# Token lists of the experts: formed on chip in all 128 partitions, indices two steps earlier

## The chip, the cores and the metric

The kernel runs on one core of a Trainium2 chip. The metric is the device time of one execution in microseconds (us); three runs of the kernel before gave a median of 2524.62 us (2524.09 to 2528.15).

## The reference, cut to what matters

A mixer layer is followed by a mixture of experts. Per token, `xn` is the normalised row; the router gives 16 logits; each of the 16 experts takes the 512 tokens with its largest logits (of 8192), and writes back a gated sum:

```python
logits = xn @ router_weight.T + router_bias
probs = jax.nn.softmax(logits, axis=-1)
_, idx = jax.lax.top_k(logits.T, top_k)              # 16 experts x 512 tokens
xe = xn[idx]
h = gelu(einsum('ecd,efd->ecf', xe, fc1_weight) + fc1_bias[:, None, :])
y = einsum('ecf,edf->ecd', h, fc2_weight) + fc2_bias[:, None, :]
contrib = (y * take_along_axis(probs.T, idx, axis=1)[:, :, None]).reshape(-1, d)
output = zeros((n_tokens, d)).at[idx.reshape(-1)].add(contrib)   # then divided by the gates' sum
```

## The kernel before, in words

The program has four stages: `prepare`, `mixer`, `choose` (which tokens each expert takes) and `experts`. The change touches only `experts` (from line 1242).

Expert e is worked on in 16 steps f of 128 hidden units. In step f TensorE runs `up(e, f)` (12 matmuls from the turned token tile `e_xet`, line 1346) and then `down(e, f - 1)` (12 matmuls from `e_hr`, the same line). ScalarE applies the Gelu and makes the rounded half of `e_hr`; VectorE makes the other half (`hidden_tail`, line 1475), turns the weights of step f + 3 in 32x32 blocks (lines 1458 and 1462) and makes the second halves of the weights of step f + 2 (lines 1468 and 1470). The order on each engine is written out by hand. The eight pairs of experts are a first pair, a loop of six and a last pair, so that experts 2 to 13 lie in a loop of two experts per round.

Beside this, the tokens of expert e + 1 are made ready during expert e:

- VectorE: one-hot tiles for e + 2 in steps 6 to 9 (lines 1499 to 1509); for e + 1, `list_blocks` in step 1 and `list_of` in step 2.
- TensorE: `make_list(e + 1)` in step 1 multiplies the one-hot tiles to a list of token numbers, a high and a low half, as four diagonal blocks. `fold_list` (line 1381) in step 2 folds the blocks by a constant matrix `fold`. The list then stands in 32 partitions of 16 numbers each.
- VectorE: `list_of` copies it out of PSUM (line 1520) and joins the halves to token numbers (line 1523).
- SP: `turn_list` writes the 2 KB list to the DRAM tensor `lists` (line 1314), waits until it is there, and reads it back eight times: four times as `idx_n` (line 1320; 16 numbers for each of the 128 partitions, the same in each group of 32) and four times as `idx` (line 1321; another order, four numbers for each partition). SP does this behind the loads of the third quarter of the weights, and only then comes to the loads of the last quarter.
- VectorE: `index` in step 5 waits for the eight loads and makes `idx_part = 4 * idx_n + part_no` (line 1482).
- GpSimd (POOL): `write_acc(e - 1)`, `rows_of(e)` (with `idx`), `scalars(e - 1)`, then `fetch(e + 1)`: 16 indirect DMAs that gather token quarters of `xn` into `e_xe` (line 1657), then `add_x1(e - 1)` (line 1713), the four adds of which each wait for ScalarE's `normalise`, steps 8 to 11.
- VectorE: `turn_tokens(e + 1)` in steps 11 to 14 turns `e_xe` (line 1488), the first of them behind a wait for all 16 gathers and ahead of the step's `hidden_tail`; `token_tails` (line 1493) follows in the same step.

For expert 0 there is nothing to lie beside: one-hot, list, indices, gathers and turning run one after another ahead of the first matmul.

Of the kernel before, what the change touches and what calls it, by code (L numbers as in the profile page):

```python
# [22 lines left out]
BF16 = mybir.dt.bfloat16  # L23
F16 = mybir.dt.float16
I32 = mybir.dt.int32
U32 = mybir.dt.uint32
# [5 lines left out]
P = 128  # L32
# [8 lines left out]
DT = D // P  # L41
# [92 lines left out]
class Core:  # L134


    def __init__(self, nc, ctx):
# [12 lines left out]
        self.xn = nc.dram_tensor("xn", [N, D], F32)  # L150
        self.lists = nc.dram_tensor("lists", [E, CAP], U32)
        self.rows = nc.dram_tensor("rows", [N, 2, PART], F32)
# [1089 lines left out]
def experts(nc, c, fc1_weight, fc2_weight, fc2_bias, of):  # L1242
    with ExitStack() as ctx:
# [21 lines left out]
        idx = sb("e_idx", [P, 2, CT], U32)  # L1265
        idx_n = sb("e_idx_n", [P, 2, NT], U32)
        idx_part = sb("e_idx_part", [P, 2, NT], U32)
# [4 lines left out]
        TG = P // HI  # L1272
        fold = sb("e_fold", [P, HI], BF16)
        blocks_out = sb("e_blocks_out", [P, 2 * LO], BF16)
        lst = sb("e_lst", [HI, 2, LO])
        lst_u = sb("e_lst_u", [HI, LO], U32)
        names = ("started w1_in0 w1_in1 w2_in0 w2_in1 b2_in0 b2_in1 w_turned w1_head w1_tail w2_head w2_tail "
                 "h_done h_ready h_head h_tail y_done y_read hot_eq hot list_done list_copied list_ready list_out idx_in0 idx_in1 idx_ready "
                 "xe_in xe_turned xe_head xe_tail rows_in gate_ready gate_summed biased_acc idx_kept acc_out moments stats scaled "
                 "normed summed given e_pool_own").split()  # L1280
        (started, w1_in0, w1_in1, w2_in0, w2_in1, b2_in0, b2_in1, w_turned, w1_head, w1_tail, w2_head, w2_tail,
         h_done, h_ready, h_head, h_tail, y_done, y_read, hot_eq, hot, list_done, list_copied, list_ready, list_out, idx_in0, idx_in1, idx_ready,
         xe_in, xe_turned, xe_head, xe_tail, rows_in, gate_ready, gate_summed, biased_acc, idx_kept, acc_out, moments, stats, scaled,
         normed, summed, given, pool_own) = sems(
            nc, ctx, *["e_" + n for n in names])
        w1_in, w2_in, b2_in, idx_in = [w1_in0, w1_in1], [w2_in0, w2_in1], [b2_in0, b2_in1], [idx_in0, idx_in1]
        w1v = fc1_weight.rearrange("e (q n b) (i d) -> e q i b n d", q=4, b=BLK, i=DT)
# [3 lines left out]
        half_rows = c.rows.ap().rearrange("n h d -> (n h) d")  # L1291
        listv = c.lists.ap().rearrange("e (h l) -> e h l", l=LO)
        idxv = c.lists.ap().rearrange("e (b t r) -> e r b t", b=BLK, r=DT)
        idx_nv = c.lists.ap().rearrange("e (b n) -> e b n", b=BLK)
        xn_parts = c.xn.ap().rearrange("n (i d) -> (n i) d", i=DT)
        LIST_AT, INDEXED, GATHERED = 1, 5, 11
        HOT_AT = 6
# [11 lines left out]
        @block.sync  # L1309
        def _(sp):  # L1310
            def turn_list(e, j):

                need(sp, list_ready, e + 1, started)
                sp.dma_start(listv[e], lst_u[:]).then_inc(list_out, 16)
                need(sp, idx_kept, e - 1, started)
                sp.wait_ge(started, 1)
                need(sp, list_out, 16 * (e + 1), started)
                for r in range(DT):
                    rows = slice(BLK * r, BLK * (r + 1))
                    sp.dma_start(idx_n[rows, j], idx_nv[e]).then_inc(idx_in[j], 16)  # L1320
                    sp.dma_start(idx[rows, j], idxv[e, r], allow_slow_non_contiguous=True).then_inc(idx_in[j], 16)  # L1321

            def pair(i):
                for j in range(2):
                    e = 2 * i + j
                    need(sp, y_read, CT * (e - 1))
                    sp.dma_start(b2[:, j], b2v[e]).then_inc(b2_in[j], 16)
                    for q in range(4):
                        n = 4 * e + q
                        need(sp, w_turned, Q * (n - 1))  # L1330
                        for part in range(DT):
                            rows = slice(BLK * part, BLK * (part + 1))
                            sp.dma_start(w1n[rows, q % 2], w1v[e, q, part]).then_inc(w1_in[q % 2], 16)  # L1333
                            sp.dma_start(w2n[rows, q % 2], w2v[e, q, part]).then_inc(w2_in[q % 2], 16)  # L1334
                        if first(e) and q == 0:
                            turn_list(0, 0)
                        if q == 2 and not final(e):
                            turn_list(e + 1, 1 - j)
            peeled(sp, PAIRS, pair)

        @block.tensor
        def _(pe):
# [36 lines left out]
            def fold_list(e):  # L1379
                pe.wait_ge(list_copied, 2 * e + 1)  # L1380
                pe.matmul(c.bank[6][0:HI, 0:2 * LO], fold[:], blocks_out[:], start=True, stop=True).then_inc(list_done, 1)

# [67 lines left out]
        def _(dve):  # L1450
# [25 lines left out]

            def index(e, i, j):

                if first(e):
                    dve.wait_ge(started, 1 + DT)  # L1480
                need(dve, idx_in[j], 16 * 2 * DT * (i + 1), started)
                dve.tensor_scalar(idx_part[:, j], idx_n[:, j], float(DT), part_no[:, 0:1], ALU.mult, ALU.add).then_inc(idx_ready, 1)

            def turn_tokens(e, d):
# [33 lines left out]
            def list_of(e):  # L1518
                dve.wait_ge(list_done, 2 * (e + 1))
                dve.tensor_copy(lst[:].rearrange("h a l -> h (a l)"), c.bank[6][0:HI, 0:2 * LO]).then_inc(list_copied, 1)  # L1520
                dve.wait_ge(list_copied, 2 * (e + 1))
                need(dve, list_out, 16 * e)
                dve.scalar_tensor_tensor(lst_u[:], lst[:, 0], float(P), lst[:, 1], ALU.mult, ALU.add).then_inc(list_ready, 1)

# [52 lines left out]
            with nc.allow_low_precision(reason="ones and zeros"):  # L1577
                dve.tensor_reduce(fold[:], c.ident[:].rearrange("p (t h) -> p h t", t=TG), AX_X, ALU.add)
            for k in range(4):
                one_hot(0, k)  # L1580
            list_blocks(0)
            list_of(0)
            turn_weights(0, 0)
            turn_weights(0, 1)
            index(0, 0, 0)
            weight_tails(0, 0)
# [10 lines left out]
            def pair(i):  # L1597
                for j in range(2):
                    e = 2 * i + j
                    for f in range(FT):  # L1600
# [11 lines left out]
                        if not final(e):  # L1612
                            if f == LIST_AT:
                                list_blocks(e + 1)
                            if f == LIST_AT + 1:
                                list_of(e + 1)
                            if f == INDEXED:
                                index(e + 1, i + j, 1 - j)
                        if not first(e) and f in (1, 2):
# [21 lines left out]
        def _(pool):  # L1641
# [8 lines left out]

            def fetch(e, i, j):

# [75 lines left out]

            fetch(0, 0, 0)

            def pair(i):
                for j in range(2):
# [6 lines left out]
                    if not final(e):  # L1739
                        fetch(e + 1, i + j, 1 - j)  # L1740
                    if not first(e):
# [31 lines left out]
```

## Time and profile before

| | |
|---|---|
| median of 3 runs | 2524.62 us |
| the profiled execution | 2522.79 us, of which the span of the trace is 2521.0 us |
| TensorE (PE) matmul busy | 2256.9 us, 90% of the span |
| VectorE (DVE) busy | 1734.3 us, 69% |
| GpSimd (POOL) busy | 1123.9 us, 45% |
| ScalarE (ACT) busy | 1003.2 us, 40% |
| mean granted clock of TensorE | 0.954 of full speed |

The trace has the time of every instruction and, where an engine was idle ahead of it, what ended that idle time; "issue" is a wait for nothing that the trace shows. Busy shares are means over all stages; the matmuls of the experts fill the time from 1031.52 us to about 2501 us of the span.

### The profile page before, as it was taken

To read this page: it belongs to the slowest core of one execution; us is meant where nothing else is said; L and a number is where in the kernel's file an instruction comes from. 1 tells how busy PE (TensorE), PEld (TensorE's weight loads), DVE (VectorE), ACT (ScalarE), POOL (GpSimd) and SP (SyncE) were. 2 spreads that over 40 slices of the span, in tenths; PEclk is the share of its full clock that TensorE was granted. 3 is DMA by queue.
4 is the path that set the end of the run, shared out by engine and by line. 5 is a ranking of instruction groups with operands and counts; after the bars stand their busy time and mean duration, and the time that the engine had idled before them with its cause. 6 is when DMAs were issued, how large, how long until landed. Compare 5 with 4: busy or idle time off the path is not lost.

```text
span 2521.0 us, 35167 instructions
## 1 busy us (share of the span) xinstructions
PE 2256.9 (90%) x10455; PEld 1791.7 (71%) x10455; DVE 1734.3 (69%) x3117; ACT 1003.2 (40%) x1669; POOL 1123.9 (45%) x1263
## 2 busy tenths in 40 slices
PE   7988999999999500699999999999999999999996
PEld 3487777777777400588877777777777777877885
DVE  6574565565655486477877787787778678777774
ACT  4563323223232200344444445444444444445443
POOL 5611546455464421335355355445445445535523
PEclk9999999999999755799999999999999999999998
DMA  8975444454442203667877777777777877867870
GB/s 291 327 252 205 159 153 171 150 185 163 162 174 74 96 9 65 120 124 157 165 160 143 151 169 136 150 167 139 154 155 138 157 152 143 158 147 146 178 157 34
DMA packets 393436, 386.46 MB, mean 153 GB/s; under 512 B 47632, under 2 KB 313888, under 8 KB 387136
## 3 DMA queue, kind: packets, MB, share of 16 engines
q1 hardware_dynamic: 362960, 298.73, 51.7%
q0 software_dynamic: 27328, 84.41, 11.2%
q8 instruction: 88, 1.44, 0.3%
q10 hardware_dynamic: 2992, 1.32, 0.2%
q14 instruction: 68, 0.56, 0.1%
HBM read 265.21 MB, written 119.16 MB: 152 GB/s over the span
## 4 chain that ended last, share of the span: by engine, by line
PE 33%; issue 7%; POOL 7%; DMA 5%; DVE 4%; SPq 3%; ACT 1%; POOLq 0%; DVEq 0%; ACTq 0%
PE bank L1346 33%; POOL e_xe L1657 7%; DMA lists<-e_lst_u 3%; DMA e_xe<-xn,e_idx_part 2%; SPq L1334 1%; SPq L1333 1%; DVE e_hr L1475 1%; SPq L1320 1%; SPq L1321 1%; DMA e_idx<-lists 1%; DVE e_w L1468 1%; PE bank L1374 0%; DVE e_xet L1493 0%; DVE e_w1t L1458 0%; DVE e_w2t L1462 0%
## 5 line engine op out<-in xcount | busy, mean ns | idle before, releaser
L1346 PE MATMUL bank<-e_xet,e_w 128*128 128x512 f32 x3072 | 742.5, 392 | 60.2 <-DVE e_xet L1493 45.7
L1346 PE MATMUL bank<-e_w,e_hr 128*128 128x512 f32 x3072 | 747.4, 393 | 23.2 <-DVE e_hr L1475 23.2
L1346 PEld LDWEIGHTS bank<-e_xet,e_w 128*128 128x128 f32 x3072 | 581.3, 189 | 183.8 <-issue 62.3
L1346 PEld LDWEIGHTS bank<-e_w,e_hr 128*128 128x128 f32 x3072 | 575.6, 189 | 151.3 <-DVE e_hr L1475 32.1
L1657 POOL DMA_INDIRECT e_xe<-xn,e_idx_part x256 | 351.2, 1372 | 335.9 <-issue 295.8
L1414 ACT ACTIVATE e_h<-bank,b 128x512 f32<-128x512 f32 x256 | 176.0, 688 | 665.2 <-issue 404.8
L776 PE MATMUL bank<-m_xt,w_in 128*128 128x512 f32 x1536 | 373.8, 399 | 6.1 <-DVE m_xt L959 6.1
L1475 DVE TENSOR_TENSOR e_hr<-e_h,e_hr 128x512 fp32r<-128x512 f32 x256 | 181.9, 711 | 259.4 <-ACT e_hr L1416 259.0
L776 PEld LDWEIGHTS bank<-m_xt,w_in 128*128 128x128 f32 x1536 | 288.2, 189 | 74.0 <-DVE m_xt L959 6.3
L1407 ACT CAST e_w<-e_w1t 128x512 fp32r<-128x512 f32 x256 | 158.2, 618 | 160.0 <-DVE e_w2t L1462 160.0
L1468 DVE TENSOR_TENSOR e_w<-e_w1t,e_w 128x512 fp32r<-128x512 f32 x256 | 197.8, 772 | 1.8
L776 PE MATMUL bank<-w_out,m_yr 128*128 128x512 f32 x768 | 189.5, 403 | 2.4 <-DVE m_yr L1015 2.2
L1458 DVE STREAM_TRANSPOSE e_w1t<-e_w1n 128x512 uint32<-128x512 uint32 x256 | 179.6, 702 | 7.1 <-DMA e_w2n<-in_L_ffn_fc_weight_dram 7.1
L1676 POOL DMA_INDIRECT rows<-e_both,e_idx_acc x60 | 60.3, 1005 | 265.2 <-DVE e_both L1540 252.2
L1470 DVE TENSOR_TENSOR e_w<-e_w2t,e_w 128x512 fp32r<-128x512 f32 x256 | 176.4, 689 | 0.0
L776 PEld LDWEIGHTS bank<-w_out,m_yr 128*128 128x128 f32 x768 | 143.3, 190 | 43.8 <-DVE m_yr L1015 10.5
L1462 DVE STREAM_TRANSPOSE e_w2t<-e_w2n 128x512 uint32<-128x512 uint32 x256 | 170.7, 667 | 0.0
L1416 ACT CAST e_hr<-e_h 128x512 fp32r<-128x512 f32 x256 | 159.0, 621 | 8.1
L1408 ACT CAST e_w<-e_w2t 128x512 fp32r<-128x512 f32 x256 | 157.8, 616 | 0.0
L865 ACT ACTIVATE m_v<-m_v,m_small 128x512 f32<-128x512 f32 x64 | 47.0, 805 | 239.7 <-POOL m_small L915 239.7
L912 POOL TENSOR_SCALAR m_small<-m_mv 128x4 f32<-128x4 f32 x16 | 3.2, 198 | 264.1 <-DVE m_mv L1037 264.1
L973 DVE BATCH_NORM_STATS2 m_six<-m_v 128x6 f32<-128x512 f32 x64 | 44.4, 694 | 96.9 <-POOL m_v L918 96.9
(246 smaller groups left out, 2509.1 us busy)
## 6 DMA issues: line engine op xcount, KB each, us to landing
e_w1n<-in_L_ffn_fc_weight_dram SPq DMA_DIRECT2D x256, 256.0 KB, 7.0
e_w2n<-in_L_ffn_fc_weight_dram SPq DMA_DIRECT2D x256, 256.0 KB, 8.0
raw<-decay SPq DMA_DIRECT2D x16, 1088.0 KB, 6.4
rows<-m_zero SPq DMA_DIRECT2D x16, 1056.0 KB, 5.4
xg<-in_L_attn_x_dram SPq DMA_DIRECT2D x16, 1024.0 KB, 7.2
x_turned<-at_in SPq DMA_DIRECT2D x16, 1024.0 KB, 4.9
at_in<-x_turned SPq DMA_DIRECT2D x16, 1024.0 KB, 5.3
m_xg<-in_L_attn_x_dram SPq DMA_DIRECT2D x16, 1024.0 KB, 7.4
```

The costliest lines, as they stand in the source:

```text
L776: ins = pe.matmul(bank, w, m, start=first_mm and n == 0, stop=last_mm and n == len(ops) - 1)
L1346: ins = pe.matmul(bank, w, m, start=first_mm and n == 0, stop=last_mm and n == len(ops) - 1)
L1407: act.copy(w1[0][:, f % 4], w1t[:, f % 2]).then_inc(w1_head, 1)
L1408: act.copy(w2[0][:, f % 4], w2t[:, f % 2]).then_inc(w2_head, 1)
L1414: act.activation(h[:, f % 2], c.bank[4 + f % 2][:], ACT.Gelu, bias=c.b1[:, e, f:f + 1]).then_inc(h_ready, 1)
L1416: act.copy(hr[0][:, f % 2], h[:, f % 2]).then_inc(h_head, 1)
L1458: dve.transpose(blocks_turned(w1t[:, f % 2]).bitcast(U32), w1n[:, q % 2].rearrange("p (i k) d -> p k i d", k=Q)[:, k].rearrange("p i (c a) ...
L1462: dve.transpose(w2t[:, f % 2].rearrange("p (n b) -> p n b", b=BLK).bitcast(U32), w2n[:, q % 2, :, k * BLK:(k + 1) * BLK].bitcast(U32)).the ...
L1468: dve.tensor_tensor(w1[1][:, f % 4], w1t[:, f % 2], f32(w1[0][:, f % 4]), ALU.subtract).then_inc(w1_tail, 1)
L1470: dve.tensor_tensor(w2[1][:, f % 4], w2t[:, f % 2], f32(w2[0][:, f % 4]), ALU.subtract).then_inc(w2_tail, 1)
L1475: dve.tensor_tensor(hr[1][:, f % 2], h[:, f % 2], f32(hr[0][:, f % 2]), ALU.subtract).then_inc(h_tail, 1)
L1657: pool.indirect_dma_start(out=xe[:, n], out_offset=None, in_=xn_parts, in_offset=at, bounds_check=DT * N - 1).then_inc(xe_in, 16)
```

## The change

The fold matrix is repeated four times, so that the fold's matmul leaves the same list in each of the four groups of 32 partitions, and the list is copied from PSUM in 128 partitions. From there VectorE makes both index tiles itself: `idx` by four instructions, one for each group of 32 partitions, and `idx_part` by two. The DRAM tensor `lists`, its write, its eight reads, the semaphores for them and SP's `turn_list` are gone. The step of `index` in expert e becomes 3 in place of 5; for expert 0 it stands right behind `list_of(0)`, ahead of the first weights to be turned.

```diff
@@ experts: tiles
-        idx_n = sb("e_idx_n", [P, 2, NT], U32)
-        fold = sb("e_fold", [P, HI], BF16)
+        fold = sb("e_fold", [P, DT, HI], BF16)
-        lst = sb("e_lst", [HI, 2, LO])
-        lst_u = sb("e_lst_u", [HI, LO], U32)
+        lst = sb("e_lst", [P, 2, LO])
+        low = sb("e_low", [P, LO])
-        LIST_AT, INDEXED, GATHERED = 1, 5, 11
+        LIST_AT, INDEXED, GATHERED = 1, 3, 11
@@ SP
-            def turn_list(e, j):
...
-                        if first(e) and q == 0:
-                            turn_list(0, 0)
-                        if q == 2 and not final(e):
-                            turn_list(e + 1, 1 - j)
@@ TensorE
-                pe.matmul(c.bank[6][0:HI, 0:2 * LO], fold[:], blocks_out[:], start=True, stop=True).then_inc(list_done, 1)
+                pe.matmul(c.bank[6][:, 0:2 * LO], fold[:].rearrange("p i h -> p (i h)"), blocks_out[:], start=True, stop=True).then_inc(list_done, 1)
@@ VectorE
-            def index(e, i, j):
-
-                if first(e):
-                    dve.wait_ge(started, 1 + DT)
-                need(dve, idx_in[j], 16 * 2 * DT * (i + 1), started)
-                dve.tensor_scalar(idx_part[:, j], idx_n[:, j], float(DT), part_no[:, 0:1], ALU.mult, ALU.add).then_inc(idx_ready, 1)
             def list_of(e):
                 dve.wait_ge(list_done, 2 * (e + 1))
-                dve.tensor_copy(lst[:].rearrange("h a l -> h (a l)"), c.bank[6][0:HI, 0:2 * LO]).then_inc(list_copied, 1)
+                dve.tensor_copy(lst[:].rearrange("p a l -> p (a l)"), c.bank[6][:, 0:2 * LO]).then_inc(list_copied, 1)
+
+            def index(e, j):
+
+                if first(e):
+                    dve.wait_ge(started, 1 + DT)
                 dve.wait_ge(list_copied, 2 * (e + 1))
-                need(dve, list_out, 16 * e)
-                dve.scalar_tensor_tensor(lst_u[:], lst[:, 0], float(P), lst[:, 1], ALU.mult, ALU.add).then_inc(list_ready, 1)
+                for r in range(DT):
+                    rows = slice(BLK * r, BLK * (r + 1))
+                    dve.scalar_tensor_tensor(idx[rows, j], lst[rows, 0].rearrange("p (t r) -> p r t", r=DT)[:, r], float(P),
+                                             lst[rows, 1].rearrange("p (t r) -> p r t", r=DT)[:, r], ALU.mult, ALU.add)
+                dve.tensor_scalar(low[:], lst[:, 1], float(DT), part_no[:, 0:1], ALU.mult, ALU.add).then_inc(low_ready, 1)
+                dve.wait_ge(low_ready, e + 1)
+                dve.scalar_tensor_tensor(idx_part[:, j], lst[:, 0], float(DT * P), low[:], ALU.mult, ALU.add).then_inc(idx_ready, 1)
...
-                dve.tensor_reduce(fold[:], c.ident[:].rearrange("p (t h) -> p h t", t=TG), AX_X, ALU.add)
+                for r in range(DT):
+                    dve.tensor_reduce(fold[:, r], c.ident[:].rearrange("p (t h) -> p h t", t=TG), AX_X, ALU.add)
             for k in range(4):
                 one_hot(0, k)
             list_blocks(0)
             list_of(0)
+            index(0, 0)
             turn_weights(0, 0)
             turn_weights(0, 1)
-            index(0, 0, 0)
             weight_tails(0, 0)
...
                             if f == INDEXED:
-                                index(e + 1, i + j, 1 - j)
+                                index(e + 1, 1 - j)
```

## Rows read from the trace of the kernel before

**Rows 1.** Busy time by stretch, experts 1, 3, 9, 14: length, engines, granted clock, DMA

```profile
1121.45:1210.53 89.08, 88.75 (x403) 72.81 (x401) 71.22 (x121) 43.65 (x72) 43.91 (x42) 1.00 0.78 158
1302.69:1396.64 93.95, 90.51 (x402) 73.81 (x401) 72.76 (x123) 43.28 (x72) 46.02 (x43) 0.98 0.75 150
1860.07:1955.66 95.59, 88.87 (x402) 72.62 (x401) 73.51 (x123) 43.69 (x72) 47.11 (x45) 1.00 0.76 150
2325.97:2414.38 88.41, 88.41 (x402) 72.90 (x401) 66.34 (x117) 43.36 (x72) 39.11 (x42) 1.00 0.80 159
```

**Rows 2.** Waits of TensorE, whole span: total us, times, longest us

```profile
PE bank L1346 <- DVE e_xet L1493: 45.7, 1, 45.7
PE bank L1346 <- DVE e_hr L1475: 23.2, 16, 3.1
PE bank L1346 <- issue: 14.5, 5, 3.9
```

**Rows 3.** Timeline of TensorE: first matmuls of experts 4, 12, 14 (start, us, [idle before])

```profile
1396.64 5.75 PE L1346 MATMUL bank<-e_xet,e_w 128*128 128x512 f32 x24 [1.64 <-issue]
...
2143.23 7.36 PE L1346 MATMUL bank<-e_xet,e_w 128*128 128x512 f32 x24 [3.94 <-issue]
...
2325.97 5.60 PE L1346 MATMUL bank<-e_xet,e_w 128*128 128x512 f32 x24
```

**Rows 4.** Timeline of all engines in expert 9, steps 3 to 5 and 11

```profile
1881.73 0.18 POOL L1699 COPY e_small<-e_small 128x4 f32<-128x4 f32 x1
1881.92 0.67 DVE L1462 STREAM_TRANSPOSE e_w2t<-e_w2n 128x512 uint32<-128x512 uint32 x1
1884.91 0.69 DVE L1475 TENSOR_TENSOR e_hr<-e_h,e_hr 128x512 fp32r<-128x512 f32 x1 [2.33 <-ACT e_hr L1416]
...
1895.73 0.23 DVE L1482 TENSOR_SCALAR e_idx_part<-e_idx_n,e_part_no 128x16 uint32<-128x16 uint32 x1 [2.27 <-DMA e_idx<-lists]
1896.98 1.19 POOL L1657 DMA_INDIRECT e_xe<-xn,e_idx_part  x1 [15.07 <-issue]
...
1923.80 1.01 POOL L1657 DMA_INDIRECT e_xe<-xn,e_idx_part  x1 [0.30 <-issue]
1927.72 0.71 DVE L1488 STREAM_TRANSPOSE e_xt<-e_xe 128x512 uint32<-128x512 uint32 x1 [5.76 <-DMA e_xe<-xn,e_idx_part]
1930.00 3.01 PE L1346 MATMUL bank<-e_w,e_hr 128*128 128x512 f32 x12 [3.12 <-DVE e_hr L1475]
```

**Rows 5.** Timeline of all engines ahead of expert 0

```profile
977.47 0.37 DVE L1578 TENSOR_REDUCE e_fold<-ident 128x32 bf16<-128x128 f32 x1 [0.54 <-PEq L1048]
...
985.90 0.18 DVE L1520 COPY e_lst<-bank 32x32 f32<-32x32 f32 x1 [0.30 <-PE bank L1381]
...
997.68 0.57 SPq L1321 DMA_DIRECT2D e_idx<-lists  x1
...
999.73 0.23 DVE L1482 TENSOR_SCALAR e_idx_part<-e_idx_n,e_part_no 128x16 uint32<-128x16 uint32 x1 [3.91 <-DMA e_idx<-lists]
...
1001.02 1.34 POOL L1657 DMA_INDIRECT e_xe<-xn,e_idx_part  x1 [22.86 <-issue]
...
1031.52 7.03 PE L1346 MATMUL bank<-e_xet,e_w 128*128 128x512 f32 x24 [45.66 <-DVE e_xet L1493]
```

**Rows 6.** Timeline of VectorE: four small instructions in four partition groups, and in one

```profile
984.81 0.79 DVE L1515 CAST e_blocks_out<-bank 32x32 bf16<-32x32 f32 x4 [1.98 <-PE bank L1374]
...
2344.18 0.38 DVE L1557 BATCH_NORM_AGGREGATE e_mv<-e_six 128x2 f32<-128x6 f32 x4
```

**Rows 7.** Timeline of GpSimd in expert 14: first and last of 16 gathers

```profile
2361.73 1.19 POOL L1657 DMA_INDIRECT e_xe<-xn,e_idx_part  x1 [14.41 <-issue]
...
2382.38 1.01 POOL L1657 DMA_INDIRECT e_xe<-xn,e_idx_part  x1 [0.30 <-issue]
```

**Rows 8.** Timeline in expert 3, step 12: a VectorE subtraction beside a GpSimd add

```profile
1375.75 2.07 DVE L1468 TENSOR_TENSOR e_w<-e_w1t,e_w 128x512 fp32r<-128x512 f32 x1
...
1375.95 1.30 POOL L1713 TENSOR_TENSOR e_done<-e_done,e_both 128x512 f32<-128x512 f32 x1
```

More of the change, by code:

```diff
@@ L150, in __init__ @@
         self.xn = nc.dram_tensor("xn", [N, D], F32)
-        self.lists = nc.dram_tensor("lists", [E, CAP], U32)
         self.rows = nc.dram_tensor("rows", [N, 2, PART], F32)
@@ L1272, in experts @@
         TG = P // HI
-        fold = sb("e_fold", [P, HI], BF16)
+        fold = sb("e_fold", [P, DT, HI], BF16)
         blocks_out = sb("e_blocks_out", [P, 2 * LO], BF16)
-        lst = sb("e_lst", [HI, 2, LO])
-        lst_u = sb("e_lst_u", [HI, LO], U32)
+        lst = sb("e_lst", [P, 2, LO])
+        low = sb("e_low", [P, LO])
         names = ("started w1_in0 w1_in1 w2_in0 w2_in1 b2_in0 b2_in1 w_turned w1_head w1_tail w2_head w2_tail "
-                 "h_done h_ready h_head h_tail y_done y_read hot_eq hot list_done list_copied list_ready list_out idx_in0 idx_in1 idx_ready "
+                 "h_done h_ready h_head h_tail y_done y_read hot_eq hot list_done list_copied low_ready idx_ready "
                  "xe_in xe_turned xe_head xe_tail rows_in gate_ready gate_summed biased_acc idx_kept acc_out moments stats scaled "
@@ L1281, in experts @@
         (started, w1_in0, w1_in1, w2_in0, w2_in1, b2_in0, b2_in1, w_turned, w1_head, w1_tail, w2_head, w2_tail,
-         h_done, h_ready, h_head, h_tail, y_done, y_read, hot_eq, hot, list_done, list_copied, list_ready, list_out, idx_in0, idx_in1, idx_ready,
+         h_done, h_ready, h_head, h_tail, y_done, y_read, hot_eq, hot, list_done, list_copied, low_ready, idx_ready,
          xe_in, xe_turned, xe_head, xe_tail, rows_in, gate_ready, gate_summed, biased_acc, idx_kept, acc_out, moments, stats, scaled,
@@ L1285, in experts @@
             nc, ctx, *["e_" + n for n in names])
-        w1_in, w2_in, b2_in, idx_in = [w1_in0, w1_in1], [w2_in0, w2_in1], [b2_in0, b2_in1], [idx_in0, idx_in1]
+        w1_in, w2_in, b2_in = [w1_in0, w1_in1], [w2_in0, w2_in1], [b2_in0, b2_in1]
         w1v = fc1_weight.rearrange("e (q n b) (i d) -> e q i b n d", q=4, b=BLK, i=DT)
@@ L1291, in experts @@
         half_rows = c.rows.ap().rearrange("n h d -> (n h) d")
-        listv = c.lists.ap().rearrange("e (h l) -> e h l", l=LO)
-        idxv = c.lists.ap().rearrange("e (b t r) -> e r b t", b=BLK, r=DT)
-        idx_nv = c.lists.ap().rearrange("e (b n) -> e b n", b=BLK)
         xn_parts = c.xn.ap().rearrange("n (i d) -> (n i) d", i=DT)
-        LIST_AT, INDEXED, GATHERED = 1, 5, 11
+        LIST_AT, INDEXED, GATHERED = 1, 3, 11
         HOT_AT = 6
@@ L1310, in _ @@
         def _(sp):
-            def turn_list(e, j):
[L1313 to L1321, printed above, removed]
             def pair(i):
@@ L1649, in _, with fetch @@
             sm = lambda k: small[:, k, :]
-            def fetch(e, i, j):
+            def fetch(e, j):
                 need(pool, idx_ready, e + 1, started)
@@ L1727, in last_scalars @@
                 pool.wait_ge(given, 16 * CT * E)
-            fetch(0, 0, 0)
+            fetch(0, 0)
             def pair(i):
@@ L1739, in pair @@
                     if not final(e):
-                        fetch(e + 1, i + j, 1 - j)
+                        fetch(e + 1, 1 - j)
                     if not first(e):
```

## The prediction

> **What bounds the kernel now.** I read the busy shares first, then the granted clock and busy time expert by expert [rows 1], then TensorE's waits [rows 2], and last the timeline around each wait. TensorE is the bound of the experts. Expert 14 shows what an expert costs with nothing late: 88.41 us, all of them busy, clock 1.00, while it too makes a list and fetches tokens for the next expert. Experts 3 and 9 take 93.95 and 95.59 us with the same instructions [rows 1]. So the question is what the difference consists of.
>
> From the start of expert 1 (1121.45) to that of expert 14 (2325.97) there are 1204.5 us for 13 experts; 13 x 88.41 is 1149.3. So 55.2 us are lost there, of two kinds.
>
> First, at the loop's five turns TensorE stands still with no releaser: 14.5 us in five waits [rows 2]. The first 24 matmuls behind such a wait then take between 5.75 us (experts 4 and 8) and 7.34 to 7.36 us (experts 6, 10, 12), against 5.60 where no wait went ahead [rows 3]: together 5.6 us. This kind is 20.1 us.
>
> Second, the rest, 35 us: TensorE waits for the second half of `e_hr`, because VectorE stood waiting for the gathers one step too long. In expert 9 the index instruction ends at 1895.96, the 16 gathers are issued from 1896.98 to 1924.81, VectorE reaches the first token transpose 5.76 us ahead of 1927.72, so at about 1921.96, waits there, makes `e_hr` after it, and TensorE has lost 3.12 us by 1930.00 [rows 4]. The waits themselves add up to 23.2 us in 16 [rows 2]; the remainder is matmuls at the lower clock behind them, seen in a clock of 0.98 and 90.51 us busy for work that takes 88.41 [rows 1].
>
> Ahead of expert 0 everything is in series: the list is copied at 985.90, goes out and back through memory, the index is made at 999.73, the first gather starts at 1001.02 and the first matmul at 1031.52 [rows 5].
>
> **The change, part by part.**
>
> *Expert 0.* From the list's copy to the first gather is now 1001.02 - 985.90 = 15.1 us [rows 5]. After the change this holds the copy (0.18), four instructions in four partition groups, two on 128x16, and the delay to GpSimd. Four small instructions in four groups took 0.79 us, four in one place 0.38 [rows 6]; I take the upper, 0.8. An index instruction is 0.23, twice with a wait between, 0.5; from its end to the first gather went 1.06 us [rows 5]. Sum 0.2 + 0.8 + 0.5 + 1.1 = 2.6, gain 12.5 us. Against it stand three more reductions for the fold matrix, 0.37 each [rows 5], on the same chain: 1.1 us. Net 11.4 us. From first gather to first matmul the work is the same, 30.5 us; this time more of it runs beside the weight loads, which SP now issues without a stop. Bounds: gathers undisturbed as in expert 14, 20.65 us between the starts of the first and last [rows 7], would give 1 to 2 us more; eight of them stretched to twice their 1.0 us would take back 8.
>
> The Trainium skill, page "VectorE: DVE Perf Modes", section "Two Vector instructions with no wait between them", says that an instruction whose operands start in another group of 32 partitions than those of the one before is held until that one has finished. The 0.79 against 0.38 us of [rows 6] agree with it, though the first also reads PSUM. With the held price the sum is the one above, without it 0.4 us smaller for expert 0.
>
> *Experts 1 to 13: the wait goes.* The index moves from step 5 to step 3 of VectorE's order. In expert 9 step 3 ends there at 1882.59 and VectorE is then idle for 2.33 us until the next `e_hr` half [rows 4]; the index of 1.3 us fits in, ends at about 1883.9, and GpSimd, which finished its scalars at 1881.91 and has idled 15.07 us since [rows 4], starts gathering at about 1885.0 in place of 1896.98: 12 us earlier. With the 27.8 us of gathers that it had, the last is issued by 1912.9; from there to the transpose went 2.9 us [rows 4], so the tokens are in at about 1916, 6 us ahead of the 1921.96 at which VectorE asks. The wait is gone in every expert if the longest, 5.76 us, is; what is late next is nothing on this path, and expert 14 shows the state without it. Gain 35 us. Floor: none of it, if the landing doesn't move; ceiling 35.
>
> *VectorE's work.* Two small instructions and the index wait (2.27 us in expert 9) leave steps 2 and 5, six small ones enter step 3: 1.3 us under 2.33 us of idle time [rows 4]. I cost this at nothing. If the cover were gone it is 1.3 us x 15 experts = 20 us; the gain side is 0.
>
> *SP.* Nine DMAs and two waits per expert leave its order between the third and the last quarter of the weights; the last quarter can be issued as soon as its buffer is free, and lies beside the gathers as before. No engine asks for it earlier than it did. Nothing.
>
> *TensorE.* The fold has the same 32 moving columns, with 128 stationary ones: nothing, at most one more small matmul time in each expert. *GpSimd* then starts its adds earlier, but they wait for ScalarE's steps 8 to 11 and end no earlier than the last of these.
>
> *The loop's turns* hang on nothing that the trace shows. The five range from 1.64 + 0.15 to 3.94 + 1.76 us [rows 3]; I leave them at 20.1. All at the lower end would give 11 more, all at the upper end take 8.5.
>
> Sum: 11.4 + 35 = 46.4 us. The profiled execution took 2522.79 us, so 2476.4; it lies 1.83 us under the median of 2524.62, and from that the forecast is 2478.2.
>
> **Rivals.**
>
> *A: the gathers start earlier and land hardly earlier.* They would be stretched by the one-hot steps and the loads of two weight quarters. For it: in expert 9 they took 27.8 us [rows 4] where expert 14, without one-hot steps, took 21.7 [rows 7]. Against: they already had both beside them, and fewer of the 16 now meet the one-hot steps. With no landing moved only expert 0's gain remains: 2524.6 - 11.4 = 2513; with half of the waits left, 2496.
>
> *B: GpSimd's adds fall on VectorE's full steps.* Beside an add of 1.30 us a VectorE subtraction took 2.07 us [rows 8], where the one of [rows 4] took 0.69. Four adds per expert now come in steps 9 to 11 rather than 11 and 12. At 1.4 us lost twice in each of 13 experts, uncovered, 36 us: 2515; with half covered, 2497. Against it: expert 14's gathers end 57.4 us into it [rows 7], so its adds begin in step 10 already, and it loses nothing [rows 1]. The Trainium skill, page "SBUF — State Buffer", section "Who interferes with whom", has a VectorE instruction with two SBUF inputs contend with a GpSimd one that reads SBUF; [rows 8] agree.
>
> *C, slower: the index overruns step 3.* VectorE's cover there is 2.33 us [rows 4]. If the six instructions and their wait took 2.33 + t, TensorE would lose up to t in each of 15 experts; from t = 46.4 / 15 = 3.1 us on, that is 5.4 us in all or 0.9 per instruction, the change is slower. At 1.0 us each, t is 3.7, and the time 2534. Against: no small VectorE instruction read here takes over 0.25 us.
>
> *D: the wait was not the index's.* GpSimd could be kept from fetching by its own order: then the earlier index changes nothing from expert 1 on, and it is 2513 again. Against: it idled 15.07 us ahead of the first gather [rows 4].
>
> **How the numbers follow.** The forecast has 0.75. A has 0.11, B 0.07, C 0.03, D 0.02, and 0.02 goes to turns of the loop that are all short. The range goes down by the 11 us of these, to 2467, and up by half of A or B, to 2498. Differences under 0.2%, 5 us, can't be told from none: faster 0.94, the same 0.03 (parts of A and B at their worst with a dear expert 0), slower 0.03 (C).
>
> **What would show it.** In the changed kernel's trace: the first gather of expert 0 within 3 us of the list's copy, and the first matmul at about 1020; the gathers of each later expert starting some 25 us into it in place of 36; no wait of VectorE for the gathers but the one ahead of expert 0; TensorE's waits for `e_hr` near 0 in place of 23.2; experts of 88.4 us save at the five turns, whose waits stay at 14.5. The forecast is wrong if waits for `e_hr` stay (A), if they move to steps 9 to 11 beside GpSimd's adds (B), or to step 4 behind the index (C).

## The result, and the profile after

The kernel after takes 2459.53 us in the median of four runs (2459.02 to 2460.77), the kernel before 2524.36 us in four runs on the same chip. The ratio is 0.9743, with a 95% interval of 0.973 to 0.9757: 64.8 us are gone where 46.4 were forecast, and the time lies 7.5 us under the lower end of the range. The profiled execution took 2459.34 us, its span fell from 2521.0 to 2457.6 us, by 63.4.

First the experts. Columns as in [rows 1]; these are experts 3, 9 and 14:

```profile
...
1287.29:1376.38 89.09, 88.35 (x402) 72.61 (x401) 72.16 (x126) 43.11 (x72) 41.84 (x42) 1.00 0.79 158
1819.58:1908.84 89.26, 88.35 (x403) 72.64 (x401) 71.45 (x126) 43.12 (x72) 40.00 (x43) 1.00 0.79 158
2262.75:2350.93 88.18, 88.18 (x402) 72.79 (x401) 65.62 (x121) 43.11 (x72) 38.66 (x42) 1.00 0.79 159
```

Expert 3 fell from 93.95 to 89.09 us and expert 9 from 95.59 to 89.26: every expert is now almost an undisturbed one. But expert 14, which lost nothing before either, is shorter too, by 0.23 us.

The waits say what is left (engine, line, what was waited for: total us, times, longest us; line 1325 answers to 1346 of before, 1460 to 1488):

```profile
PE bank L1325 <- issue: 3.9, 5, 0.9
...
DVE e_xt L1460 <- DMA e_xe<-xn,e_idx_part: 10.4, 1, 10.4
```

Against [rows 2], the 16 waits for `e_hr` are gone without a trace: VectorE waits for gathers once, ahead of expert 0, where it waited 16 times before (78.3 us, 16.9 of them ahead of expert 0). That was forecast. The first row here was not: the five waits at the loop's turns, with no releaser, are 3.9 us in place of 14.5, and none is over 0.9.

The 63.4 us of the span, by the starts of the experts:

| where | before | after | gain | forecast |
|---|---|---|---|---|
| up to the first matmul of expert 0 | 1031.52 | 1021.25 | 10.3 | 11.4 |
| experts 1 to 13, waits for gathers | 35 | 0 | 35 | 35 |
| experts 1 to 13, the loop's turns | 20.1 | 5.4 | 14.7 | 0 |
| experts 1 to 13, 0.23 us of each | 3.0 | 0 | 3.0 | 0 |
| experts 0 and 14, the tail | | | 0.4 | 0 |

Experts 1 to 13 took 1204.5 us and take 1151.8 (1110.92 to 2262.75); 13 x 88.18 is 1146.3, so 5.4 or 5.5 us are left at the turns. What the turns gave is what the forecast missed.

Step 3 of expert 9, all engines (start us, us, engine, line, instruction, [idle before it <- what ended it]), and the last gather, the first of GpSimd's adds and VectorE's first token transpose:

```profile
1841.79 0.62 DVE L1501 SCALAR_TENSOR_TENSOR e_idx<-e_lst 32x4 uint32<-32x4 f32 x4
...
1842.70 0.17 DVE L1505 SCALAR_TENSOR_TENSOR e_idx_part<-e_lst,e_low 128x16 uint32<-128x16 f32 x1
1843.89 1.19 POOL L1640 DMA_INDIRECT e_xe<-xn,e_idx_part  x1 [3.06 <-issue]
1844.19 0.69 DVE L1454 TENSOR_TENSOR e_hr<-e_h,e_hr 128x512 fp32r<-128x512 f32 x1 [1.32 <-ACT e_hr L1395]
...
1865.92 1.01 POOL L1640 DMA_INDIRECT e_xe<-xn,e_idx_part  x1 [0.31 <-issue]
1867.86 1.29 POOL L1696 TENSOR_TENSOR e_done<-e_done,e_both 128x512 f32<-128x512 f32 x1 [0.93 <-ACT e_done L1401]
...
1881.15 0.70 DVE L1460 STREAM_TRANSPOSE e_xt<-e_xe 128x512 uint32<-128x512 uint32 x1
```

Against [rows 4]: the six index instructions are under way from 1841.79 to 1842.87, 1.08 us, and VectorE still idles 1.32 us behind them, so they are wholly covered. The first gather starts 24.3 us into the expert (36.9 before). The last ends at 1866.93, 47.3 us into it, 14 us before VectorE asks for the tokens.

Ahead of expert 0, answering to [rows 5]:

```profile
977.64 1.20 DVE L1561 TENSOR_REDUCE e_fold<-ident 128x32 bf16<-128x128 f32 x4 [0.54 <-PEq L1047]
...
986.90 0.19 DVE L1492 COPY e_lst<-bank 128x32 f32<-128x32 f32 x1 [0.30 <-PE bank L1360]
...
989.39 1.33 POOL L1640 DMA_INDIRECT e_xe<-xn,e_idx_part  x1 [11.06 <-issue]
...
999.70 2.25 DVE L1471 TENSOR_TENSOR e_hot_hi<-pos_hi,iota_hi 128x2048 bf16<-128x2048 bf16 x1
999.75 3.08 POOL L1640 DMA_INDIRECT e_xe<-xn,e_idx_part  x1 [0.30 <-issue]
...
1021.25 1.19 PE L1325 MATMUL bank<-e_xet,e_w 128*128 128x512 f32 x2 [34.38 <-DVE e_xet L1465]
```

From the copy to the first gather it is 2.49 us, where 15.1 stood.

Last, a turn of the loop, from expert 9 to 10: SP's last weight load ahead of TensorE's turn (it belongs to expert 10's second quarter), TensorE's last matmuls of the round, and its first behind the turn. Before:

```profile
1943.44 1.16 SPq L1334 DMA_DIRECT2D e_w2n<-in_L_ffn_fc_weight_dram  x1
...
1946.45 5.60 PE L1346 MATMUL bank<-e_w,e_hr 128*128 128x512 f32 x24
1955.66 1.82 PE L1346 MATMUL bank<-e_xet,e_w 128*128 128x512 f32 x4 [3.61 <-issue]
```

After:

```profile
1895.81 1.00 SPq L1317 DMA_DIRECT2D e_w2n<-in_L_ffn_fc_weight_dram  x1
...
1902.33 5.60 PE L1325 MATMUL bank<-e_w,e_hr 128*128 128x512 f32 x24
1908.84 3.48 PE L1325 MATMUL bank<-e_xet,e_w 128*128 128x512 f32 x14 [0.91 <-issue]
```

SP's last load is issued 7.5 us ahead of TensorE's last matmul of the round before (1944.60 to 1952.05), and 11.1 us ahead of it after (1896.81 to 1907.93). The DMA engines are therefore busy until about 1951 before, 1 us ahead of the end, and until about 1903.3 after, 4.6 us ahead: in the stretches below (us, engines' busy time, clock, DMA share, GB/s) the share drops from 1.14 to 0.02 in the microsecond that ends at 1952.00. Before:

```profile
1950.00:1951.00 1.00, 1.00 (x7) 0.81 (x6) 1.00 (x3) 0.00 (x0) 0.00 (x0) 1.00 1.14 151
1951.00:1952.00 1.00, 1.00 (x5) 0.55 (x3) 1.00 (x5) 0.00 (x0) 0.00 (x0) 1.00 0.02 4
```

After:

```profile
1902.00:1903.00 1.00, 1.00 (x6) 0.81 (x5) 0.34 (x1) 0.34 (x1) 0.00 (x0) 1.00 1.25 178
1903.00:1904.00 1.00, 1.00 (x6) 0.83 (x5) 0.00 (x0) 0.97 (x3) 0.00 (x0) 1.00 0.30 45
```

### The profile page after: what moved, and what is told of

Read it like the earlier page. It is cut to its first block, busy times and chain, and to the rows that moved or that the text cites. A ratio compares the mean times of both kernels' runs of the same rounds, so it can differ in the third digit from the quotient of the medians.

```text
span 2457.6 us, 34837 instructions
## 1 busy us (share of the span) xinstructions
PE 2238.7 (91%) x10455; PEld 1785.8 (73%) x10455; DVE 1718.1 (70%) x3184; ACT 997.5 (41%) x1669; POOL 1069.5 (44%) x1263
## 3 DMA queue, kind: packets, MB, share of 16 engines
q10 hardware_dynamic: 2992, 1.32, 0.2%
## 4 chain that ended last, share of the span: by engine, by line
PE 57%; DVE 1%; issue 1%; POOL 1%; DMA 0%; ACT 0%; POOLq 0%; DVEq 0%
PE bank L1325 57%; PE bank L1353 1%; POOL e_xe L1640 1%; POOL out_dram L1688 0%; DVE e_both L1522 0%; DVE e_six L1548 0%; DMA e_xe<-xn,e_idx_part 0%; DVE e_hot_hi L1471 0%; DVE e_xet L1465 0%; DVE e_xt L1460 0%; DVE e_done L1557 0%; DVE e_done L1554 0%; ACT e_xet L1406 0%; DVE e_hot_tok L1478 0%; DVE e_fold L1561 0%
## 5 line engine op out<-in xcount | busy, mean ns | idle before, releaser
L1325 PE MATMUL bank<-e_w,e_hr 128*128 128x512 f32 x3072 | 738.7, 390 | 0.0
L1640 POOL DMA_INDIRECT e_xe<-xn,e_idx_part x256 | 299.9, 1171 | 156.3 <-issue 128.4
L1447 DVE TENSOR_TENSOR e_w<-e_w1t,e_w 128x512 fp32r<-128x512 f32 x256 | 175.4, 685 | 1.8
L1696 POOL TENSOR_TENSOR e_done<-e_done,e_both 128x512 f32<-128x512 f32 x60 | 77.4, 1291 | 139.9 <-ACT e_done L1401 139.8
```

What stands on the lines that cost most here:

```text
L1325: ins = pe.matmul(bank, w, m, start=first_mm and n == 0, stop=last_mm and n == len(ops) - 1)
L1447: dve.tensor_tensor(w1[1][:, f % 4], w1t[:, f % 2], f32(w1[0][:, f % 4]), ALU.subtract).then_inc(w1_tail, 1)
L1640: pool.indirect_dma_start(out=xe[:, n], out_offset=None, in_=xn_parts, in_offset=at, bounds_check=DT * N - 1).then_inc(xe_in, 16)
```

## The experiments

The theory to test, T: TensorE's wait at a turn follows the loads of the next expert's second quarter. SP issues them when VectorE has turned the weights that they replace (the semaphore `w_turned`); VectorE turned them late because it stood waiting for gathers; so the loads ran up to the turn. Its rival, P: the wait goes with what SP no longer does, nine DMAs and two waits in each expert. Further runs take the two halves of the change apart and test the two small terms.

**1. The list on the chip, the indices still in step 5** (the kernel after, one part undone).

```diff
-        LIST_AT, INDEXED, GATHERED = 1, 3, 11
+        LIST_AT, INDEXED, GATHERED = 1, 5, 11
```

> The changed kernel with the index back in step 5; the lists still stay on chip. Theory T (TensorE's wait at the loop's turn ends when the next expert's second quarter of weights has come in, and that quarter was late because VectorE stood waiting for the gathers in step 11): the gathers start some 35 us into an expert (36 to 37 before, 24.3 after), VectorE's wait for them comes back at 3 to 4 us, TensorE's waits for e_hr at some 10 us in all, and the turns' waits at 6 to 10 us in place of 3.9: 2475 to 2485 us. Theory P (the turns' waits go with SP's nine DMAs and two waits per expert, whatever VectorE does): the same return of the e_hr waits, but the turns stay at 3.9 us: 2470 to 2475 us.

Measured: 2504.29 us (2502.37 to 2506.09), ratio 0.9919 (0.9903 to 0.9936). Both theories missed the time: more of the waits for gathers came back than either had said (22.6 us for `e_hr`, where both said some 10). Its waits, columns as above:

```profile
PE bank L1325 <- DVE e_hr L1454: 22.6, 14, 1.8
...
PE bank L1325 <- issue: 10.6, 5, 2.9
...
DVE e_xt L1460 <- DMA e_xe<-xn,e_idx_part: 67.5, 16, 10.3
```

In expert 9 (from 1849.03) the gathers start 35.2 us into it, 1.7 earlier than before, take 28.0 us and end 63.2 us into it (64.7 before): the way through memory was mostly hidden behind VectorE's own steps, and it is the step that sets when GpSimd starts. So the halves are worth about 19 us (the list on the chip: 10 ahead of expert 0, 3 in the list step, the rest at the turns) and 45 us (the earlier step). The turns wait 10.6 us, between those of before (14.5) and after (3.9): P had said 3.9, T 6 to 10. The table behind run 8 comes back to it.

**2. The second quarter's loads later by themselves** (the kernel after; the loads wait for one more step's weights to be turned).

```diff
-                        need(sp, w_turned, Q * (n - 1))
+                        need(sp, w_turned, Q * (n - 1) + (1 if q == 1 and not first(e) else 0))
```

> The changed kernel; only SP waits for one more turned weight step (some 5.4 us) ahead of the loads of an expert's second quarter of weights, except in expert 0. Nothing else moves, and the quarter is still in before VectorE asks for it. Theory T: the five waits at the loop's turns come back, to 3 to 6 us each, with 1.7 us of slow matmuls behind each: 20 to 35 us more than the changed kernel, 2480 to 2495 us. Theory P: the turns stay at 3.9 us in all and the time at 2459.5.

Measured: 2485.58 us (2482.15 to 2487.0), ratio 0.9845 (0.9829 to 0.9862). SP's last load is issued 5.5 us ahead of the end of expert 9's last matmul (1918.19 to 1923.64), VectorE waits for no gathers behind those of expert 0, SP has the short order of the kernel after, and the turns are dearer than before (20.1 us for 14.5). Its wait at the turns:

```profile
PE bank L1325 <- issue: 20.1, 5, 4.4
```

And its timeline at the turn from expert 9 to 10:

```profile
1917.01 1.18 SPq L1317 DMA_DIRECT2D e_w2n<-in_L_ffn_fc_weight_dram  x1
1918.04 5.60 PE L1325 MATMUL bank<-e_w,e_hr 128*128 128x512 f32 x24
1927.81 2.50 PE L1325 MATMUL bank<-e_xet,e_w 128*128 128x512 f32 x5 [4.17 <-issue]
```

Experts 1 to 13 take 1177.4 us in place of 1151.8: 16.2 in the waits, the other 9 in slower matmuls behind them. T holds, P falls: late loads alone bring the waits back.

**3. VectorE asks for the tokens one step later, lists through memory** (the kernel before).

```diff
-        LIST_AT, INDEXED, GATHERED = 1, 5, 11
+        LIST_AT, INDEXED, GATHERED = 1, 5, 12
```

> The kernel before, lists through memory and index in step 5, with the turning of the gathered tokens in steps 12 to 15 in place of 11 to 14: the gathers get one step more. Theory T: VectorE's waits for the gathers fall below 0.5 us, the e_hr waits go, SP's loads of the second quarter come some 6 us earlier, and the turns fall to about 1 us each: 2524 - 35 - 14 = 2475 us. Theory P: the e_hr waits go and the turns stay at 14.5 us: 2489 us.

Measured: 2479.05 us (2477.59 to 2482.75), ratio 0.982 (0.9803 to 0.9836). One number changed in the kernel before gives 44 us (from 2523.32 in the runs beside it). Its waits:

```profile
PE bank L1346 <- issue: 7.5, 5, 2.1
...
DVE e_xt L1488 <- DMA e_xe<-xn,e_idx_part: 22.9, 6, 16.9
```

The waits for `e_hr` are gone, VectorE's waits but the first fell from 61.4 to 6.0 us, and with SP's full order the turns fell from 14.5 to 7.5 us. That is T once more, from the other side, though three of the five turns still wait 1.55 to 2.11 us where T had said about 1.

**4. SP's work put back, with nothing behind it** (the kernel after, with nine DMAs that nobody reads and the wait for the list).

```diff
+                        if first(e) and q == 0:
+                            unused(0, 0)
+                        if q == 2 and not final(e):
+                            unused(e + 1, 1 - j)
```

> The changed kernel with SP's work put back and unused: at the old place SP waits until the list is there, then issues nine DMAs of the old shapes (from the bias of the second layer into tiles that no one reads). Theory T: the turns stay at about 1 us each and the time within 2 us of 2459.5, but for expert 0, whose loads of the second quarter go out later. Theory P: the turns' waits come back to 14.5 us with slow matmuls behind them: 2474 us.

Measured: 2461.65 us (2460.69 to 2463.9), ratio 0.9752 (0.9735 to 0.9768); that is within 2.1 us of the kernel after, with overlapping intervals, and the turns stay short (its wait there):

```profile
PE bank L1343 <- issue: 4.9, 5, 1.3
```

So SP's nine DMAs were costed rightly at nothing, as far as these times tell.

**5. The wide fold alone** (the kernel before; the constant matrix four times, a 128-wide matmul, the list read from 32 partitions as before). It tests the 0.23 us by which every expert is shorter.

```diff
-                pe.matmul(c.bank[6][0:HI, 0:2 * LO], fold[:], blocks_out[:], start=True, stop=True).then_inc(list_done, 1)
+                pe.matmul(c.bank[6][:, 0:2 * LO], fold[:].rearrange("p i h -> p (i h)"), blocks_out[:], start=True, stop=True).then_inc(list_done, 1)
```

> The kernel before with the fold matrix repeated four times and its matmul 128 columns wide; the list is still read from 32 partitions and goes through memory. In the changed kernel's trace an expert without any wait takes 88.19 us in place of 88.41. If the width of the stationary matrix does that: 88.2 us for expert 14, some 0.2 us less in each of 15 experts, 0.8 us more ahead of expert 0; in all 2 to 3 us faster than the kernel before, which is under what these runs tell apart, so the trace decides. If it is SP's DMAs or VectorE's list instead: 88.41 us stays.

Measured: 2521.93 us (2515.93 to 2528.75), ratio 0.999 (0.9978 to 1.0002): in the time it can't be told from none. The trace tells it. The fold and the matmuls behind it in expert 1, on TensorE's timeline, in the kernel before:

```profile
1133.44 0.19 PE L1381 MATMUL bank<-e_blocks_out,e_fold 128*32 128x32 bf16 x1
1133.56 3.03 PE L1346 MATMUL bank<-e_w,e_hr 128*128 128x512 f32 x12
1136.43 0.84 PE L1346 MATMUL bank<-e_xet,e_w 128*128 128x512 f32 x3
```

And in this kernel:

```profile
1135.17 0.19 PE L1381 MATMUL bank<-e_blocks_out,e_fold 128*128 128x32 bf16 x1
1135.21 2.97 PE L1346 MATMUL bank<-e_w,e_hr 128*128 128x512 f32 x12
1138.02 1.75 PE L1346 MATMUL bank<-e_xet,e_w 128*128 128x512 f32 x7
```

Behind a fold with 32 stationary columns the next matmul starts 0.12 us after it and the 12 take 2.87 us; behind one with 128 it is 0.04 and 2.81, as in the kernel after. With the matmuls ahead of it that is the 0.23 us. Expert 14 as a whole doesn't show it here: it takes 88.51 us, not the 88.2 expected, because 0.3 us go at a later step that has no fold (the 12 matmuls at 2388.54). From the start of the 12 matmuls ahead of the fold to the end of the 12 behind it went 5.81 us in expert 14 of the kernel before, 5.57 in this one and 5.57 in the kernel after.

**6. Other work out of the way of expert 0** (the kernel after; the fold's reductions behind the one-hot tiles of expert 0, the one-hot tiles of expert 1 behind expert 0's tokens).

```diff
+            for k in range(4):
+                one_hot(0, k)
             with nc.allow_low_precision(reason="ones and zeros"):
...
-            for k in range(4):
-                one_hot(0, k)
...
-            for k in range(4):
-                one_hot(1, k)
...
             token_tails(0, 0, DT - 1)
+            for k in range(4):
+                one_hot(1, k)
```

> The changed kernel with two pieces of VectorE's work moved off the chain ahead of expert 0: the fold matrix is made behind the first one-hot tiles, while TensorE makes the list, and the one-hot tiles of expert 1 behind the turning of expert 0's tokens. The copy of the list is 1.2 us earlier, less what of the 1.2 us outlasts TensorE's 1.9 us; the gathers, three of which took 1.2 to 3.1 us in place of 1.0 beside those one-hot tiles, take 2 us less. First matmul at 1018 in place of 1021.25, 3 us less in all: 2456.5 us. If the gathers' pace is set by the weight loads beside them and not by the one-hot tiles: 1 us less, 2458.5.

Measured: 2459.34 us (2457.17 to 2460.8), ratio 0.974 (0.9724 to 0.9756), the same as the change. The stretch itself is shorter, on the timeline ahead of expert 0:

```profile
979.78 2.29 DVE L1471 TENSOR_TENSOR e_hot_hi<-pos_hi,iota_hi 128x2048 bf16<-128x2048 bf16 x1 [0.54 <-PEq L1047]
...
990.42 1.33 POOL L1640 DMA_INDIRECT e_xe<-xn,e_idx_part  x1 [9.96 <-issue]
...
1010.49 1.01 POOL L1640 DMA_INDIRECT e_xe<-xn,e_idx_part  x1 [0.30 <-issue]
...
1019.12 3.32 PE L1325 MATMUL bank<-e_xet,e_w 128*128 128x512 f32 x7 [31.22 <-DVE e_xet L1465]
```

From VectorE's first instruction to the first matmul it takes 39.3 us instead of 43.6 (977.64 to 1021.25). The gathers start 20.1 us apart from first to last instead of 23.2, with the weight loads still beside them; so the weight loads alone don't stretch them. But this execution came to the stage 2.1 us later, and about 1 us went back in slower first matmuls (expert 0 takes 90.61 us in place of 89.67). A gain of some 3 us in one stage isn't shown by the times.

**7. The earlier step, lists through memory** (the kernel before).

```diff
-        LIST_AT, INDEXED, GATHERED = 1, 5, 11
+        LIST_AT, INDEXED, GATHERED = 1, 3, 11
```

> The kernel before with the index in step 3 and the lists still through memory: the other part of the change by itself. The eight loads land some 33 us into an expert, VectorE comes to the index at 22: it waits about 11 us there, is 9 us late for step 4's e_hr, and TensorE with it, in each expert, while the wait for the gathers in step 11 goes. 14 x 9 = 126 us more, less the 35 and some of the turns: 2580 to 2620 us. If the loads come in earlier because nothing else asks for them: faster than 2524.

Measured: 2611.31 us (2608.2 to 2614.42), ratio 1.0342 (1.0315 to 1.0369). Its waits:

```profile
PE bank L1346 <- DVE e_hr L1475: 99.0, 15, 8.1
...
PE bank L1346 <- issue: 5.1, 5, 1.3
...
DVE e_idx_part L1482 <- DMA e_idx<-lists: 183.4, 16, 13.4
```

The indices can't be in step 3 while the list goes through memory: VectorE then waits for it up to 13.4 us in that step, ahead of `e_hr`. So the earlier step needs the list on the chip; neither half gives what both give.

**8. The second quarter's loads later still** (the kernel after; two steps). It asks whether TensorE waits until the loads are done (T1) or shares the DMA engines with them (T2).

```diff
-                        need(sp, w_turned, Q * (n - 1))
+                        need(sp, w_turned, Q * (n - 1) + (2 if q == 1 and not first(e) else 0))
```

> The changed kernel with the loads of the second quarter two weight steps later in place of one. Theory T1 (at the turn TensorE's next instructions come only when the loads ahead of them are through): the loads now end some 6 us behind the turn, its waits grow to 8 to 10 us each, 2505 to 2520 us. Theory T2 (the fetch shares the DMA queues with the loads, so that it is slowed but doesn't wait for their end): the waits stay at 4 to 5 us each as with one step, 2483 to 2490 us.

Measured: 2487.34 us (2486.7 to 2490.8), ratio 0.9855 (0.9836 to 0.9875). The timeline at the turn from expert 9 to 10:

```profile
1927.82 1.23 SPq L1317 DMA_DIRECT2D e_w2n<-in_L_ffn_fc_weight_dram  x1
1931.69 5.50 PE L1325 MATMUL bank<-e_xet,e_w 128*128 128x512 f32 x16 [2.74 <-issue]
```

And a microsecond behind it, as a stretch (busy times, clock, DMA share, GB/s):

```profile
1934.00:1935.00 1.00, 1.00 (x4) 0.81 (x3) 0.00 (x0) 0.00 (x0) 0.66 (x1) 0.50 1.25 177
```

TensorE goes on at 1931.69 while the DMA engines are still full at 1935: it does not wait for the loads' end, and T1 falls. The time lies in T2's range, but the waits, 2.52 to 5.21 us, spread beyond its 4 to 5, and that TensorE shares the DMA engines is not shown by this.

With this the turns of all eleven profiles can be laid side by side: how long ahead of the end of TensorE's last matmul of the round SP has issued its last load, and how long TensorE then waits.

| SP's last load ahead of TensorE's last matmul by | turns, kernels | wait of TensorE |
|---|---|---|
| 10.0 to 11.4 us | 27: after, runs 4, 6, 7, 9, two of run 3 | 0.69 to 1.32 us |
| 8.8 to 9.4 us | 11: two of before, four of run 1, three of run 3, two of run 5 | 1.55 to 2.25 us |
| 6.7 to 7.9 us | 7: three of before, one of run 1, three of run 5 | 2.88 to 3.94 us |
| 5.1 to 5.6 us | 5: run 2 | 3.29 to 4.41 us |
| 0.1 to 1.5 us behind it | 5: run 8 | 2.52 to 5.21 us |

The order is the same in kernels with and without the way through memory, with and without VectorE's waits; only with loads that run past the turn (last row) does it not go on. Run 1, whose turns came out between, fits: four of its five lie in the second row, as only two of before do.

**9. The indices in step 4** (the kernel after).

```diff
-        LIST_AT, INDEXED, GATHERED = 1, 3, 11
+        LIST_AT, INDEXED, GATHERED = 1, 4, 11
```

> The kernel after with the next expert's indices made in step 4 of 16 instead of step 3. Step 4 of the kernel after begins some 6 to 7 us behind step 3, so the first gather should start about 30 us into an expert. Theory G (the gathers take the 24 to 25 us that they take in the kernel after): they end at about +54 to +55, ahead of VectorE's turn to the token transpose at +60 or so; no VectorE wait for gathers, SP's second-quarter loads issued as early as in the kernel after, turns at about 5 us in all, time 2456 to 2463. Theory H (the gathers take 28 us as with step 5, since they run beside more of VectorE's and GpSimd's other work): they end at +58 to +59, VectorE waits 0 to 1 us in some experts, the turns cost up to 5 us more; time 2463 to 2475. If TensorE's wait for e_hr in step 3 of the kernel after is the index's, it goes away (under 1 us in all) or turns up in step 4.

Measured: 2460.96 us (2460.19 to 2461.74), ratio 0.9751 (0.9735 to 0.9767). Its waits:

```profile
PE bank L1325 <- issue: 5.1, 5, 1.3
...
DVE e_xt L1460 <- DMA e_xe<-xn,e_idx_part: 13.8, 4, 10.3
```

In expert 9 (from 1819.85) the gathers start 29.8 us into it and end 54.6 us into it, with the time and the turns as theory G said. Against G, VectorE waits in three experts, 3.5 us in all; TensorE waits not at all for `e_hr`. So steps 3 and 4 are alike in time, and between 4 and 5 the 43 us are decided.

## Why the prediction was wrong, point by point

**The failing step: "I leave them at 20.1".** The loop's turns were taken to "hang on nothing that the trace shows", and so as independent of the change. They fell to 5.4 us. These 14.7 us are most of the 17.0 by which the span gained more than forecast (18.4 by the medians); the 3.0 us of the fold and 0.4 at the ends go with them, and expert 0 gave 1.1 less. The size and the bounds failed alike: the gain allowed for, "all at the lower end", was 11 us, and it was made from the five turns of one profile, in each of which SP's last load came 9.1 us ahead or less (10.2 to 11.1 after). The releaser was not in the row, but the timeline around the row had what moves the wait: SP's loads of the next expert's second quarter (the turn of before, above), which wait for VectorE. Whoever shortens a wait of VectorE moves these loads. The prediction named SP's last quarter and found "No engine asks for it earlier than it did", but it did not follow the quarter behind it to the turn. Run 2 shows that late loads are enough to bring the turns back (26 us slower), runs 3 and 4 that SP's nine DMAs are not the cause. How the loads lengthen the wait stays open (last section).

**"Nothing, at most one more small matmul time" for the fold.** The sign was wrong: a wider stationary matrix made each list step 0.23 us shorter, 3.0 us over 13 experts (the step around the fold in run 5).

**Expert 0, 10.3 us for 11.4.** From copy to gather 2.49 us against 2.6, and the three more reductions 0.83 us (1.20 less 0.37) against 1.1: both right. Missed was the part called "the same, 30.5 us": from first gather to first matmul it is 31.9, and 1.25 us of the difference are longer gathers. The one at 999.75 took 3.08 us beside `e_hot_hi` of expert 1, where 1.01 is usual; but before, one beside the same instruction took 2.65, so this is 0.43 us of it. The other 0.83 are the two gathers ahead of that one, 1.35 and 1.50 us, whose cause is not shown. In run 6, with those tiles moved away, all but the first took 1.01. The Trainium skill, page "SBUF — State Buffer", section "Who interferes with whom", infers that a `tensor_tensor` on VectorE leaves the making of GpSimd's DMA descriptors alone; here the gather beside a bf16 `TENSOR_TENSOR` of 2.25 us took 2.65 us before and 3.08 after, and 1.01 with that instruction moved away in run 6, and the measurement decides.

**The waits for gathers, 35 us: right, in size and in mechanism.** The index fits in step 3 with 1.32 us to spare, its instructions took 1.08 us for the 1.3 forecast, the first gather came 24.3 us into the expert (forecast 25) and no wait of VectorE is left. What was given as 12 us earlier is 12.6.

**Rival A (gathers land hardly earlier)** is what run 1 is, with the indices in step 5: there the gathers took 28.0 us and ended 1.5 us earlier. In step 3 they took 23 us and ended 17 us earlier; that fewer of them then meet the one-hot steps fits, but no run separates it. Over the whole span one took 1171 ns in the mean, for 1372 before.

**Rival B (GpSimd's adds on VectorE's full steps)** did not come. The adds came earlier, 48.3 us into expert 9, but 59 of the 60 start while VectorE turns weights, most of them released by ScalarE's `e_done`: VectorE's subtractions at line 1447 took 685 ns in the mean, for 772 at line 1468 before, where the 2.07 us of [rows 8] stands. The earlier gathers freed GpSimd to add when released, not in a row behind them.

**Rival C** (index overruns step 3) did not come: 1.08 us under the cover. What an overrun costs is seen in run 7, where the index has to wait for the list in that step: 86 us slower. **Rival D** (not the index's wait) is refuted by the gathers' new start.

## What to carry to other kernels

A wait "with no releaser" that comes back at one place of a loop is not a constant: lay it beside what the DMA engines do just ahead of it, and ask which engine's progress lets those transfers start, since the edit at hand may move it. When a result is needed several steps later, the step in which a producer is *allowed* to start can be worth more than the time that it takes (45 us here against 19 for the shorter way), and one number that says when a consumer asks is worth a run of its own (run 3, 44 us from `11` to `12`). Moving an index earlier pays only once its input is there: run 7.

## What the runs showed of the hardware that was not expected

**A turn of the loop costs TensorE 0.7 to 5.2 us, and the time of the last loads ahead of it decides much of that.** The waits stand at the five turns of the loop and at no other change of experts. With SP's last load 10 us or more ahead of the last matmul they are 0.69 to 1.32 us (27 turns), with 5.1 to 5.6 us 3.29 to 4.41. The Trainium skill, page "Runtime: NRT & Kernel Launch", section "Instruction fetch mechanics", says that a taken branch to code outside the window that an engine holds stalls it until a DMA has fetched that code. The place of the waits agrees with it, and so does a queue of the kind "instruction" in the profile after (packets, MB, share of 16 engines):

```profile
q8 instruction: 88, 1.44, 0.3%
```

That is 16 KB to a packet. In the trace after, 16 KB cross the otherwise empty DMA engines about 2 us ahead of TensorE's last matmul at each of the five turns; from expert 9 to 10 it is this stretch, 16 GB/s for a microsecond:

```profile
1906.00:1907.00 1.00, 1.00 (x6) 0.84 (x5) 1.00 (x2) 0.00 (x0) 0.00 (x0) 1.00 0.06 16
```

The same block stands alone 1.5 to 2.1 us ahead of the end in all 38 turns of the first two rows of the table. In the other 17 the loads still run at that moment, and the waits are 2.52 us and more. If the block is TensorE's code, it would meet the weight loads there, and run 8 agrees in part: TensorE goes on in the midst of the loads, late but not at their end. But traffic during the wait is not what holds TensorE in the kernel before. There the wait of 3.61 us begins at 1952.05, when the engines are empty:

```profile
1952.00:1953.00 1.00, 0.05 (x1) 0.00 (x0) 1.00 (x3) 0.00 (x0) 0.06 (x1) 1.00 0.00 0
```

So that the wait is one for code, and that the loads delay it, is argued and not shown: the trace names no releaser, and no run here takes the loop away.

**The wait brings slower matmuls with it.** Behind the 3.61 us at 1955.66 the next 24 matmuls took 7.34 us, behind the 0.91 us at 1908.84 they took 5.75. In run 8 the granted clock is 0.50 in the microseconds behind the turn, the lower of its two levels (1.2 of 2.4 GHz). So a turn's price is more than its wait: 20.1 us before for 14.5 us idle.

**Width of a small matmul between large ones.** One with 32 stationary columns between matmuls with 128 cost about 0.2 us more than one with 128 and the same 32 moving columns, though its own time stands as 0.19 us in both rows of run 5.
